# Slot fills spread over the attention batches, last residuals on VectorE, first shared step and routing moved

## What was changed

The fills are issued 5 tiles at a time in batches 0 to 14, none ahead of attention. GpSimd no longer computes the last two residuals; VectorE does (`late_residual`), and computes their statistics at once. Shared step 0 of TensorE comes directly behind attention, ahead of the late logits. The rows of the last batch are turned ahead of `turn_pair(3)`, the early and late choices of experts are made one step sooner, both halves of the weights in step 8 (before: 9 and 10), and pieces 3 and 4 are cast in steps 8 and 9 (before: 3 and 4). Piece 26 is still cast in step 31.

```diff
@@ -107,8 +107,7 @@
 
     NT = (TOP * TT * P + E * (P - 1)) // P
 
-    FILL = 4
-    FILL_FIRST = 24
+    FILL = -(-NT // (B - 1))
 
     ROW = 2 * D + 32
 
@@ -130,7 +129,7 @@
 
         qk = nc.dram_tensor("qk_split", [B, 2, 2, NH, DH, S], F16, kind="Internal").ap()
 
-        slots = nc.dram_tensor("slots", [(FILL_FIRST + FILL * (B - 4)) * P, ROW // 2], U32, kind="Internal").ap()
+        slots = nc.dram_tensor("slots", [FILL * (B - 1) * P, ROW // 2], U32, kind="Internal").ap()
 
         slots_h = slots.bitcast(F16)
         slots_k = slots.rearrange("(k p) w -> p k w", p=P)
@@ -404,8 +403,8 @@
                 turn_rows(b, b % 2)
             turn_pair(2, 0)
             turn_rows(B - 2, 0)
+            turn_rows(B - 1, 1)
             turn_pair(3, 1)
-            turn_rows(B - 1, 1)
 
             def store_shared(m):
                 sp.wait_ge(y_ready, m + 1)
@@ -416,13 +415,10 @@
                 load_piece(sp, expert_piece((k - 3) // 3, (k - 3) % 3), k % 2)
 
             for n in range(4, TT):
+                if 9 <= n < PIECES + 4:
+                    next_piece(n - 4)
                 if n % 2 == 0:
                     store_shared(n // 2 - 2)
-                if n == 5:
-                    next_piece(5)
-                    next_piece(6)
-                if 10 <= n < PIECES + 3:
-                    next_piece(n - 3)
                 if n % 2 == 1 and 3 < n // 2 + 2 < B:
                     turn_pair(n // 2 + 2, n // 2 % 2)
 
@@ -557,11 +553,12 @@
             for b in range(2, 4):
                 finish(b, b % 2, 0)
             looped(pool, 2, 4, B, finish)
-            finish(B, 0, 0)
+            scale(B - 2, 0)
+            row_low(B - 4, 0)
+            x1_factors(B - 3, 1)
             scale(B - 1, 1)
+            x1_factors(B - 2, 0)
             row_low(B - 3, 1)
-            residual(B - 1, 1)
-            x1_factors(B - 2, 0)
             row_low(B - 2, 0)
             x1_factors(B - 1, 1)
             row_low(B - 1, 1)
@@ -579,7 +576,7 @@
             pool.wait_ge(routed, 1)
             pool.wait_ge(meta_set, 2)
             pool.wait_ge(pad_out, 16)
-            pool.wait_ge(slots_filled, 16 * B)
+            pool.wait_ge(slots_filled, 16 * (B - 1))
             for k in range(TOP):
                 for t in range(TT):
                     nc.gpsimd.indirect_dma_start(
@@ -647,14 +644,6 @@
             store_split(B - 1, 3)
 
 
-            def fill_slots(first, count):
-                act.dma_start(slots_k[:, at(first, count)],
-                              pad_row[:].unsqueeze(1).broadcast_to([P, count, ROW // 2])).then_inc(slots_filled, 16)
-
-            act.wait_ge(pad_set, 1)
-            for k in range(4):
-                fill_slots(FILL_FIRST // 4 * k, FILL_FIRST // 4)
-
             act.wait_ge(nabs_ready, 1)
             nc.scalar.activation(zt[:], zt[:], ACT.Exp).then_inc(exp_ready, 1)
             act.wait_ge(exp_ready, 1)
@@ -691,6 +680,12 @@
                 piece = shared_pieces[:, k, 0] if isinstance(k, int) and k < 3 else w16[:, at(k), 0].rearrange(
                     "p o n -> p (o n)")
                 nc.scalar.activation(piece, stage[:, slot], ACT.Copy, scale=W_SCALE).then_inc(piece_hi, 1)
+
+            def fill_slots(b):
+                act.dma_start(slots_k[:, at(FILL * b, FILL)],
+                              pad_row[:].unsqueeze(1).broadcast_to([P, FILL, ROW // 2])).then_inc(slots_filled, 16)
+
+            act.wait_ge(pad_set, 1)
 
             def decays_and_normal(b, u, i):
                 for pair in range(NH // 2):
@@ -699,8 +694,8 @@
                         normal_rows(b - 4, u)
                     if pair == 2 and within(b, 2, B):
                         normal_heads(b - 2, u)
-                if not isinstance(b, int) or 2 <= b < B - 2:
-                    fill_slots(FILL * b + (FILL_FIRST - 2 * FILL), FILL)
+                if not isinstance(b, int) or b < B - 1:
+                    fill_slots(b)
                 if isinstance(b, int):
                     if b in (1, 2, 4):
                         k = b // 2 if b > 1 else 0
@@ -745,26 +740,24 @@
             def shared_step(n, p, i):
                 gate_silu(n, p)
                 hid_high(n, p)
-                if isinstance(n, int) and n in (3, 4):
-                    piece_high(n, n % 2, n // 2)
-                if not isinstance(n, int) or n >= 10:
+                if not isinstance(n, int) or n >= 8:
                     piece_high(n - 5, 1 - p, i - 3 + p)
 
             normal_rows(B - 4, 0)
             normal_heads(B - 2, 0)
             normal_rows(B - 3, 1)
             normal_heads(B - 1, 1)
+            normal_rows(B - 2, 0)
             act.wait_ge(h_ready, NH // 2 * B)
-            shared_step(0, 0, 0)
-            normal_rows(B - 2, 0)
-            shared_step(1, 1, 0)
+            gate_silu(0, 0)
             normal_rows(B - 1, 1)
+            hid_high(0, 0)
             act.wait_ge(residual_added, B)
-            for n in range(2, 7):
+            for n in range(1, 6):
                 shared_step(n, n % 2, n // 2)
             act.wait_ge(gap_ready, 1)
             nc.scalar.activation(top[:, 4], top[:, 3], ACT.Exp, scale=1.0 / W_SCALE).then_inc(gap_exp, 1)
-            for n in range(7, 12):
+            for n in range(6, 12):
                 shared_step(n, n % 2, n // 2)
             looped(act, 2, 12, TT, shared_step)
 
@@ -1070,6 +1063,10 @@
                 dve.wait_ge(meta_set, 1)
                 nc.vector.tensor_tensor(meta[:, :, 0:E], tmp[:], pos[:], ALU.add).then_inc(meta_set, 1)
 
+            def weights():
+                softmax_weights()
+                expert_weights()
+
             def routing_ranks():
                 dve.wait_ge(numbers, 1)
 
@@ -1141,31 +1138,45 @@
                 hid_low(n, p)
                 if p == 0 and (not isinstance(n, int) or n >= 4):
                     shared_y(half - 2, 4 + u // 2)
-                if isinstance(n, int) and n in (3, 4):
-                    piece_low(n, n % 2)
-                if not isinstance(n, int) or n >= 10:
+                if not isinstance(n, int) or n >= 8:
                     piece_low(n - 5, 1 - p)
                 if between:
                     between()
 
+            def late_residual(b, slot):
+                h_n, x_n = hbuf[:, slot], xs[:, TPB * b:TPB * (b + 1)]
+                dve.wait_ge(h_normal, b + 1)
+                order.then(nc.vector.tensor_tensor(h_n, h_n, ln_gain[:].unsqueeze(1).broadcast_to([P, TPB, D]), ALU.mult))
+                dve.wait_ge(residual_added, b)
+                nc.vector.tensor_tensor(x_n, x_n, h_n, ALU.add).then_inc(residual_added, 1)
+                for t in range(TPB):
+                    residual_stats(b, slot, t)
+                dve.wait_ge(x1_stats, b + 1)
+                dve.wait_ge(x1_rstd, b - 1)
+                residual_mean_var(b, slot)
+
             mix_and_finish(B, 0, 0)
-            mix_and_finish(B + 1, 1, 0)
+            dve.wait_ge(h_read, 2 * B)
+            head_stats(B - 1, 1)
+            dve.wait_ge(h_stats, B)
+            head_mean_var(B - 1, 1)
+            late_residual(B - 2, 0)
+            late_residual(B - 1, 1)
             read_logits(EARLY_TILES)
             shared_step(0, 0, 0)
-            shared_step(1, 1, 0)
-            mix_and_finish(B + 2, 0, 0)
             dve.wait_ge(lg_read, 1)
             first_choice(EARLY_TILES)
+            shared_step(1, 1, 0)
+            second_choice(EARLY_TILES)
             shared_step(2, 2, 0)
-            second_choice(EARLY_TILES)
             shared_step(3, 3, 0)
-            shared_step(4, 0, 1)
-            shared_step(5, 1, 1, late_choices)
-            shared_step(6, 2, 1, routing_ranks)
-            shared_step(7, 3, 1, expert_starts)
-            shared_step(8, 0, 2, both_slots)
-            shared_step(9, 1, 2, softmax_weights)
-            shared_step(10, 2, 2, expert_weights)
+            shared_step(4, 0, 1, late_choices)
+            shared_step(5, 1, 1, routing_ranks)
+            shared_step(6, 2, 1, expert_starts)
+            shared_step(7, 3, 1, both_slots)
+            shared_step(8, 0, 2, weights)
+            for n in (9, 10):
+                shared_step(n, n % 4, 2)
             shared_step(11, 3, 2, tile_experts)
             shared_step(12, 0, 3, tile_borders)
             for n in range(13, 16):
@@ -1329,6 +1340,8 @@
                 heads(B - 1, pair)
 
             def late_logits(b):
+                if b == B - 6:
+                    pe.wait_ge(h_read, 2 * B)
                 if b == B - LAG:
                     pe.wait_ge(h_read, 2 * B)
                 for t in range(TPB):
@@ -1408,21 +1421,21 @@
                 up_pair(n, p, q, sw)
 
             pe.wait_ge(piece_lo, 3)
+            shared_step(0, 0, 0)
             late_logits(B - 6)
             late_logits(B - 5)
-            shared_step(0, 0, 0)
+            shared_step(1, 1, 0)
             pe.wait_ge(lg_read, 1)
             late_logits(B - 4)
-            shared_step(1, 1, 0)
```

(4 more changed lines are left out.)

## The computation

```python
def _mlstm_cell(q, k, v):                       # per sequence; k = v = context
    ig, fg = gates(concat(q, k, v))             # 8 heads each
    cs = cumsum(log_sigmoid(fg))
    log_D = where(causal, cs[:, :, None] - cs[:, None, :], -inf) + ig[:, None, :]
    D_mat = exp(log_D - max(log_D))
    C = einsum('hsd,htd->hst', qh, kh) / sqrt(DH) * D_mat
    h = einsum('hst,htd->hsd', C / (max(abs(C.sum(-1)), exp(-max_log_D)) + EPS), vh)
    return layernorm(h) * ln_scale

def _ffn(x):                                    # x: layer-normed rows
    gate_out = x @ gate_w
    top_v, top_i = top_k(gate_out, 2)
    w = softmax over the two chosen experts, 0 elsewhere
    out = sum over experts of swiglu(x, ew1, ew2, ew3) * w
    return out + swiglu(x, sw1, sw2, sw3)

x = x + tanh(g_xattn) * _mlstm(layernorm(x), ctx, ctx)
x = x + tanh(g_ffn) * _ffn(layernorm(x))
```

## Where the time went without the edit

| | us |
|---|---|
| median of 3 runs | 687.66 (686.58 to 690.05) |
| the profiled execution, its own time | 688.5 |
| its span in the trace | 686.8 |
| last store of `qk_split` issued | 59.30 |
| first attention matmul | 81.12 |
| last attention matmuls (L1290) end, about | 234.15 |
| first matmuls of shared steps 0, 1, 2 | 236.71, 244.28, 249.87 |
| first scatter issued | 295.73 |
| first expert matmul | 387.96 |

### Profiler output for the unedited kernel

One profiled execution on the slowest core, in us unless ns is written; L12 is line 12 of the kernel. 1 busy time (PEld: TensorE's weight loads), 2 busy tenths in 40 slices (PEclk: granted clock), 3 DMA queues, 4 the chain that ended last, 5 costly groups with the idle time before them and its releaser, 6 DMA issues.

```text
span 686.8 us, 17589 instructions
## 1 busy us (share of the span) xinstructions
PE 599.3 (87%) x5110; PEld 457.8 (67%) x5111; DVE 376.1 (55%) x872; ACT 313.1 (46%) x508; POOL 301.4 (44%) x353
## 2 busy tenths in 40 slices
PE   0585399999999888978999699999999999999991
PEld 0574298999999777867887455656566565665650
DVE  5886469887777637787667433333333333333330
ACT  0465144666666453434554334444444444444440
POOL 8300004666767750067777213434344343343432
PEclk9987599999999789999999899999999999999996
DMA  7899835987665135268999488888888888888882
GB/s 219 262 338 324 232 97 164 207 172 188 183 183 137 37 63 124 63 202 272 286 286 294 127 139 136 138 135 137 139 137 137 135 138 137 132 141 135 140 115 38
DMA packets 248963, 114.45 MB, mean 167 GB/s; under 512 B 165073, under 2 KB 242129, under 8 KB 248929
## 3 DMA queue, kind: packets, MB, share of 16 engines
q1 hardware_dynamic: 197424, 74.89, 49.3%
q0 software_dynamic: 13344, 18.36, 15.5%
q10 hardware_dynamic: 38160, 20.77, 10.5%
HBM read 36.30 MB, written 41.35 MB: 113 GB/s over the span
## 4 chain that ended last, share of the span: by engine, by line
PE 58%; DMA 12%; POOL 11%; DVE 7%; issue 6%; SPq 3%; ACT 2%; POOLq 0%; DVEq 0%; ACTq 0%
PE ps L1376 24%; PE ps L1384 12%; POOL slots L585 10%; PE ps L1290 10%; DMA out_dram<-y,slot_meta 4%; PE ps L1223 2%; SPq L345 2%; DMA qk_split<-split 2%; PE ps L1273 2%; PE ps L1352 2%; PE ps L1264 2%; PE ps L1259 2%; DMA slot_xt<-xr 2%; DMA xs<-in_x_dram 1%; DVE cmat L912 1%
## 5 line engine op out<-in xcount | busy, mean ns | idle before, releaser
L1376 PE MATMUL ps<-w,slot_xt 128*128 x852 | 197.3, 382 | 5.4 <-DMA slot_xt<-slots 5.4
L600 POOL DMA_INDIRECT out_dram<-y,slot_meta x71 | 110.0, 1549 | 187.9 <-DMA out_dram<-y,slot_meta 146.3
L1126 DVE TENSOR_TENSOR hid<-act_g,ps 128x512 f32<-128x512 f32 x103 | 70.8, 687 | 147.6 <-PE ps L1376 120.3
L1376 PEld LDWEIGHTS ps<-w,slot_xt 128*128 128x128 f16 x852 | 83.8, 98 | 92.3 <-issue 8.0
L1384 PE MATMUL ps<-w,stage 128*128 x852 | 106.1, 275 | 3.3 <-DMA stage<-stage 3.3
L1384 PEld LDWEIGHTS ps<-w,stage 128*128 128x128 f16 x852 | 83.6, 98 | 29.2 <-issue 4.7
L1352 PE MATMUL ps<-xt,shared_pieces 128*128 128x256 f16 x768 | 93.1, 280 | 5.5 <-issue 2.8
L1290 PE MATMUL ps<-v_ext,cmat 128*128 128x46 f32 (+1 forms) x768 | 97.0, 288 | 0.4 <-DVE hbuf L939 0.4
L775 ACT ACTIVATE stage<-hid 128x512 f16<-128x512 f32 x71 | 44.7, 630 | 108.9 <-DVE hid L1126 108.9
L585 POOL DMA_INDIRECT slots<-xr,slot_i x64 | 68.6, 1072 | 55.9 <-DVE xr L1071 36.6
L1290 PEld LDWEIGHTS ps<-v_ext,cmat 128*128 128x128 f32 x768 | 91.9, 194 | 0.5 <-issue 0.5
(11 more groups left out here) (182 smaller groups left out, 735.1 us busy)
## 6 DMA issues: line engine op xcount, KB each, us to landing
stage<-in_L_ffn_ew_dram SPq DMA_DIRECT2D x22, 512.0 KB, 4.5
qk_split<-split ACTq DMA_DIRECT2D x16, 512.0 KB, 4.6
slots<-pad_row ACTq DMA_DIRECT2D x12, 544.0 KB, 3.0
qs<-qk_split SPq DMA_DIRECT2D x48, 128.0 KB
ks<-qk_split SPq DMA_DIRECT2D x48, 128.0 KB
xs<-in_x_dram SPq DMA_DIRECT2D x16, 256.0 KB, 3.8
c_raw<-in_ctx_dram SPq DMA_DIRECT2D x16, 256.0 KB, 5.9
out_dram<-y SPq DMA_DIRECT2D x16, 256.0 KB, 3.3
```

What stands on the lines that cost most here:

```text
L600: nc.gpsimd.indirect_dma_start(out=out, out_offset=bass.IndirectOffsetOnAxis(ap=slot_meta[:, u, E:E + 1], axis=0), in_=y[:, u % 2], in_off ...
L1126: nc.vector.tensor_tensor(hid[:], act_g[:], ps[:, 2 + p], ALU.mult).then_inc(hid_ready, 1)
L1376: last = nc.tensor.matmul(ps[:, 2 * m + p], x_t[:, D * a + P * c:D * a + P * (c + 1)], w, start=k == 0, stop=k == len(terms) - 1)
```

## Expected

TensorE was taken as full in attention, most shared steps and the expert stage, so time is won only in three idle gaps: 4.5 + 1.5 + 1.6 = 7.6 us, from 687.66 to 680.0 us, range 675.5 to 684.5.

## Measured

Change in run time: -1.1%.

| | before | after |
|---|---|---|
| median, us | 687.57 (4 runs) | 679.97 (679.54 to 681.21, 4 runs) |
| ratio, 95% interval | | 0.9887 (0.9858 to 0.9917) |
| span of the profiled execution | 686.8 | 677.8 |
| last store of `qk_split` issued | 59.30 | 60.72 |
| first attention matmul | 81.12 | 76.96 |

The kernel is 1.13% faster. The last line moved by 8.79 us, and the stage behind it, full on TensorE, kept its length (span end minus first expert matmul is 298.8 before and 298.6 after). The traced execution of the kernel before took 688.5 us and that of the kernel after 679.54, so the traces differ by 9.0 us where the medians differ by 7.6.

A forecast was written before the change was run, and what follows sets the result against it.

The forecast's parts named there:

- The fills hold ScalarE's queue and fill the DMA engines: First gap, 60 to 81 us: without fills ahead of it, attention starts about 4.5 us sooner than 81.12.
- Step 2 of the shared expert starts no sooner: Second gap, 234 to 250 us: step 2 needs step 0's hidden rows, behind two late residuals and two row norms.
- The later steps come sooner by a further 1.5 us: Second gap, after step 2: steps 1 to 3 us sooner as last rows and choices come sooner; counted as 1.5 us.
- the forecast's rival: Slower kernel: half clock into steps 2 and 3, VectorE's full step 8 stalls the steps; 691 us, chance of slower 0.04.
- three gaps of TensorE: Where TensorE idles: 60 to 81 us, 234 to 250 us and 382.6 to 388 us; time is won only there.
- The scatters leave the path: Third gap, 382.6 to 388 us: routing ready some 9 us sooner, last weight piece remains, so only 1.6 us comes through.
- its two wrong terms: The 1.5 us of the second gap (later shared steps) and the 1.6 us of the third (start of the experts).

## Review

### Why the prediction was right, and where it was not

The time came out at 679.97 us, where 680.0 was forecast, a fall of 7.6 us as forecast. The main causes are two. Taking the 24 tiles of padding fills away from the end of stage one gave 4.15 us alone (687.8 to 683.65), and putting them back into the changed kernel cost 4.4 us. The other 3.4 us come from the experts' start, which needs both the scattered rows and the last weight piece: the routing was brought 4.6 us closer to the end of attention, and a new order of the SyncE queue took away the stalls that would have made the piece late. Neither pays without the other: the queue order alone on the kernel before took 686.67 us (ratio 0.9988, its interval includes 1), and the changed kernel with the old queue order took 685.81 us, no better than the fills alone. The forecast had the first cause right and the second in the wrong form, and that its sum met the time so closely is luck.

- **The fills hold ScalarE's queue and fill the DMA engines; 4.5 us.** Right, in its parts too, and a little low. From stage one's last store to attention it took 16.2 us instead of 21.8, 5.6 us less; in absolute time attention started 4.16 us sooner, as stage one itself ended 1.42 us later in that trace. The two groups of three key loads issued in 1.44 us each instead of 4.23 and 1.44, and the store of the gate parts, estimated at 2 to 3 us instead of 5.09, landed in 2.59. ScalarE's first exponential came 3.98 us after the last store instead of 5.67, 1.7 us for a forecast of 1.5. Before, the gate parts then stood 1.35 us behind key loads that SyncE was still issuing; this wait, now 0.02 us, the forecast named without a figure of its own. These three, 1.7, 1.3 and 2.5, make 5.5 of the 5.6 us. That the medians show 4.15 to 4.4 us for them is within the 2 us or so to which the medians are known. The store was issued on SyncE's queue and the fills on ScalarE's, so a separate queue did not shield it. The Trainium skill, "DMA: Bandwidth & Descriptors", section "Queues, rings and completion order", says that each DMA engine takes packets in turn from all queue rows that have work for it; the store's 5.09 us with the fills and 2.59 without agree with that.
- **Step 2 of the shared expert starts no sooner.** Right: 17.5 us after the end of attention instead of 15.7, because the hidden rows of step 0 wait behind both late residuals and the row norms (TensorE idled 4.44 us for VectorE's part of them).
- **The later steps come sooner by a further 1.5 us, since the last rows and choices are there earlier.** Wrong. Counted from the end of attention, step 8 began 1.3 us later than before (45.8 instead of 44.5) and step 11 3.1 us later (59.4 instead of 56.3). The last 1.8 us of it were lost in steps 8 to 10, which took 13.6 us instead of 11.8; VectorE's step 8 now carries a weight piece and both halves of the routing weights, and with the weights computed in steps 9 and 10 again the three steps took 12.1 us. Such a stall was part of the forecast's rival, priced at 691 us in all. It was real, some 1.5 us, and the kernel could afford it as it brought the scatters forward and later steps gained more. That the last residuals are on VectorE belongs here too: with them back on GpSimd the first scatter came 7.3 us later, and two executions took 686.40 and 687.02 us, though part of that is the order of work in that kernel.
- **Nothing was said of steps 11 to 31, and there 6.9 us were won.** This step was missing altogether: the forecast listed three gaps of TensorE, and the idle time in these steps is in none of them. Each of these weight pieces is loaded after the same cast as before. But the transposing load of the next rows, on the same SyncE queue, used to stand behind a load that waits for the cast of its own step, and now stands behind one that waits for the cast of the step before. TensorE idled 5.5 us ahead of its first products in that stretch before, and not at all after. With the old order put back into the changed kernel it idled 7.8 us there in all, and the kernel took 685.81 us.
- **The scatters leave the path; what remains is the last weight piece, 1.6 us.** Wrong, as a consequence. The piece came 9.0 us sooner, and the scattered rows were there to be read only 8.7 us sooner, so the scatters still set the start: TensorE waited 5.56 us for the scattered rows and the piece had been cast 1.8 us before it began. With the weights computed in steps 9 and 10 again the scatters started 8.0 us later, the experts 7.8 us later, and the kernel took 684.72 us. The last step of the sum gave 0, not 1.6.
- **The sum.** In the traces the first expert tile came 8.79 us sooner: 4.16 at the start of attention, 0.97 in attention, 4.62 from its end to the first scatter, less 0.96 in the scatters and transposes. The 0.97 is not assigned: over the runs with spread fills, attention took 151.6 to 154.4 us, so it is no more than their scatter. The forecast's 4.5 + 1.5 + 1.6 hit the total by luck: its two wrong terms, 3.1 us together, happen to be near the 3.4 us that routing and queue order gave in another way.

### What to carry to other kernels

Where a stage starts on the later of two chains, move both or expect nothing: the queue order alone gave nothing that can be told from noise (686.67 us for 687.8), and the earlier routing with the old queue order took 685.81 us, no better than the spread fills alone at 683.65. Read every queue as a list of waits: a transfer with slack of its own is late when it stands behind another's semaphore, and a diff that only swaps two lines of an issuing loop can move more than one that moves arithmetic. Bulk traffic that nobody needs yet belongs where the DMA engines have room, not at a hand-over through DRAM, and here the choice of queue did not hide it.

### What the runs showed of the hardware that was not expected

Starting step 0 directly behind attention did not save its clock. TensorE's granted clock had already fallen while it was busy, in the last 24 matmuls of attention, which are of form 128x46. These are they, in the kernel after, and then the busy time by stretch (stretch, us, busy of PE, PEld, DVE, ACT and POOL with their counts, granted clock, DMA share, GB/s):

```profile
225.06 3.96 PE L1301 MATMUL ps<-v_ext,cmat 128*128 128x46 f32 x24 [0.36 <-DVE hbuf L932]
```

```profile
225.00:226.00 1.00, 0.94 (x9) 0.98 (x9) 0.90 (x5) 0.00 (x0) 0.78 (x3) 1.00 0.00 0
226.00:227.00 1.00, 1.00 (x10) 1.00 (x8) 0.93 (x7) 0.42 (x1) 0.91 (x3) 0.78 0.00 0
227.00:228.00 1.00, 1.00 (x7) 1.00 (x6) 0.28 (x1) 0.97 (x3) 1.00 (x3) 0.50 0.00 0
...
229.00:233.70 4.70, 4.70 (x27) 3.42 (x25) 4.35 (x16) 2.41 (x5) 3.78 (x9) 0.53 0.29 59
```

It fell from 1.00 (2.4 GHz) to 0.50 (1.2 GHz) with TensorE busy for 0.94 to 1.00 of every microsecond from 225 to 228, so the 24 matmuls of step 0 took 5.03 us, against 5.13 before, where TensorE had stood mostly idle ahead of them, and 2.78 in step 1. The kernel before shows the same: from 231 to 232 us TensorE was busy for 1.00 us and its clock fell, 0.66 on the mean, and from 232 to 233 us it was busy for 1.00 us at 0.50. The Trainium skill, "TensorE: Matmul & The Clock Gate", section "Part 1: The HAM clock gate (the "warmup" mystery)", has the clock at half rate when idle and at full rate when busy. Here a stretch that the records call busy lost the clock, so the busy time of a stretch of small matmuls does not tell that it is kept; the granted clock does.
